# Four graph layers on one core: a GpSimd drain behind every fourth gather

**Profiler page.** The page is one execution under the profiler, slowest core; times in us unless marked ns, Lnnn a source line. Parts: engine busy times, 40 slices in busy tenths (PEclk is TensorE's granted clock), DMA queues, the critical chain, the costliest instruction groups (busy, mean ns, idle before and its releaser), DMA issues. The chain is left out here.

```text
span 10511.7 us, 129336 instructions
## 1 busy us (share of the span) xinstructions
PE 6091.1 (58%) x27369; PEld 4864.3 (46%) x27370; DVE 4113.2 (39%) x9347; ACT 1786.5 (17%) x5309; POOL 5215.9 (50%) x5246
## 2 busy tenths in 40 slices
PE   3567656756675666667456533457854564555454
PEld 2456545644564455456344423345643453444343
DVE  5344434444444444444222523337761223224124
ACT  3222222222222222222332110001210000000000
POOL 2654464455446545645565445530036655655655
PEclk9788877877887788788778865558977787778777
DMA  4332332333233323323322044423312222222322
GB/s 149 108 93 85 98 103 84 99 95 99 85 94 105 91 88 99 104 85 90 93 81 78 28 140 162 148 96 131 114 58 84 86 74 85 86 78 72 88 78 72
DMA packets 423906, 995.27 MB, mean 95 GB/s; under 512 B 124608, under 2 KB 190016, under 8 KB 407360
## 3 DMA queue, kind: packets, MB, share of 16 engines
q0 software_dynamic: 246800, 677.71, 22.2%
q1 hardware_dynamic: 152608, 293.79, 8.5%
q10 hardware_dynamic: 24336, 22.16, 0.6%
HBM read 858.93 MB, written 134.35 MB: 94 GB/s over the span
## 5 line engine op out<-in xcount | busy, mean ns | idle before, releaser
L283 POOL DMA_INDIRECT ring<-node_table,idx x4608 | 4506.5, 978 | 3680.4 <-issue 1662.3
L250 DVE SCALAR_TENSOR_TENSOR S<-iota,block_start,dst_f 128x512 f32<-128x512 f32 x1900 | 1423.5, 749 | 3289.6 <-remote 1866.6
L497 PE MATMUL psAT<-ring,S 128*128 128x256 f32 x7600 | 2022.2, 426 | 1033.8 <-DVE AGG L614 924.9
L321 PE MATMUL psAT<-ring,S 128*128 128x256 f32 x6080 | 1703.0, 442 | 1526.3 <-DVE AGG L365 699.9
L497 PEld LDWEIGHTS psAT<-ring,S 128*128 128x128 f32 x7600 | 1598.2, 216 | 1390.6 <-DVE S L250 732.0
L321 PEld LDWEIGHTS psAT<-ring,S 128*128 128x128 f32 x6080 | 1331.1, 225 | 1893.9 <-issue 980.0
L656 DVE TENSOR_TENSOR ring<-ring,psE 128x256 f32<-128x256 f32 x2560 | 877.0, 416 | 747.3 <-remote 362.6
L566 ACT ACTIVATE ring<-ring 128x256 f32<-128x256 f32 x2560 | 841.2, 407 | 1267.1 <-issue 669.5
L283 POOL DMA_INDIRECT ring<-att_table,idx x512 | 494.1, 965 | 468.0 <-issue 468.0
L438 PE MATMUL psE<-we_stk,stk 128*128 128x256 bf16 x2560 | 427.7, 306 | 318.6 <-DVE ring L656 172.2
L750 PE MATMUL psAT<-shared,S 128*128 128x9 f32 x1520 | 340.1, 363 | 391.8 <-DVE shared L796 301.4
(11 more groups left out here) (304 smaller groups left out, 4785.8 us busy)
## 6 DMA issues: line engine op xcount, KB each, us to landing
stk<-stack_table SPq DMA_DIRECT2D x320, 256.0 KB
ring<-node_table,idx POOLq DMA_INDIRECT x4608
rows_table<-ring SPq DMA_DIRECT2D x64, 1072.0 KB
ring<-rows_table SPq DMA_DIRECT2D x64, 1072.0 KB, 4.9
node_table<-tab ACTq DMA_DIRECT2D x136, 128.0 KB
stack_table<-stk SPq DMA_DIRECT2D x64, 256.0 KB, 2.0
node_table<-tab SPq DMA_DIRECT2D x96, 128.0 KB, 1.7
ring<-att_table,idx POOLq DMA_INDIRECT x512
```

The costliest lines, as they stand in the source:

```text
L250: nc.vector.scalar_tensor_tensor(S[:, 4 * g:4 * g + 4, :], iota[:, :].unsqueeze(1).to_broadcast([P, 4, P]), block_start[:, bass.ds(blk, 1) ...
L283: nc.gpsimd.indirect_dma_start(ring[:, q, 0:gw], None, table, bass.IndirectOffsetOnAxis(ap=idx[:, q:q + 1], axis=0)).then_inc(gathered[q], 16)
L321: ins = nc.tensor.matmul(psA[:, 0:D], S[:, u, :], ring[:, q, 0:D], start=(u == 0), stop=(u == U - 1))
L497: ins = nc.tensor.matmul(psA[:, 0:D], S[:, u, :], ring[:, U * ob + u, 0:D], start=(u == 0), stop=(u == U - 1))
```

**Timings so far.**

- Time, median of 3 runs: 10485.12 us (10456.76 to 10509.34)
- Profiled execution, its own time: 10513.86 us
- Span of the profile: 10511.7 us
- TensorE matmul busy: 6091.1 us (58%)
- GpSimd (POOL) busy: 5215.9 us (50%)
- VectorE (DVE) busy: 4113.2 us (39%)
- ScalarE (ACT) busy: 1786.5 us (17%)
- Granted TensorE clock, mean: 0.783

**Task.**

```python
# layer 0, five rounds (h_in = h + vn[batch])
emsg = relu(h_in[src] + edge_attr @ We[l] + be[l])
agg  = segment_sum(emsg, dst, num_segments=N)
t    = relu((h_in + agg) @ W1[l] + b1[l]) @ W2[l] + b2[l]   # then norm, relu, residual
# layer 1, weighted
agg  = segment_sum(x[src] * edge_weight[:, None], dst, N)
# layer 2, attention over edges
alpha = leaky_relu(a_src[src] + a_dst[dst], 0.2)            # softmax over the edges of a target
out   = segment_sum(h[src] * coef[:, :, None], dst, N)
# layer 3, three rounds
out   = segment_sum((h @ W)[src] * norm[:, None], dst, N) + b
x = layernorm(x + layer(x))                                 # after each of the four
```

**Patch.** Inside the loop over the eight gathers of an octet, GpSimd executes a drain after the fourth and after the eighth gather. Buffers, semaphores and all other engines' instructions stay as they were.

```diff
                         nc.gpsimd.indirect_dma_start(
                             ring[:, q, 0:gw], None, table,
                             bass.IndirectOffsetOnAxis(ap=idx[:, q:q + 1], axis=0)).then_inc(gathered[q], 16)
+                        if q % 4 == 3:
+                            pool.drain()
```

**Effect.** Run time went up by 9.0%.

The kernel with the drains takes 11431.79 us (11423.23 to 11437.67, 8 runs) against 10489.23 us before (10454.73 to 10511.03, 8 runs): a ratio of 1.0899, 95% interval 1.0881 to 1.0917, or 942 us more. The forecast was 10,620 us, in a range that ended at 10,830 us.

What follows compares the result with a forecast made beforehand. It took GpSimd's issue of gathers, partly hidden by waits for free octets, to set the pace: 730 exposed drains at 0.2 us are 146 us, rounded down to 135; 10,485 + 135 = 10,620 us, range 10,480 to 10,830 us.

Steps and rivals of the forecast that it cites:

- the price of a drain: On GpSimd behind gathers: one added drain costs 0.1 to 0.34 us, taken as 0.2 us.
- The exposure: Drains that lengthen the time: 410 of 512 in plain and weighted passes, 320 of 640 in message passes; 730 in all.
- none in the attention pass: Pass over the attention table: 1.7 us per gather, longer than GpSimd needs, so its waits hide the drains; none count.
- the direction: Whole kernel: slower by over 0.5%, chance 0.64; within 0.5% 0.30, faster by over 0.5% 0.06.

**Why the prediction was wrong.**

**Main cause.** GpSimd gathers rows by indirect DMAs, eight to an octet, 64 octets to a pass, in ten passes. A drain on GpSimd waits until the gathers issued before it have landed in SBUF. It ended 0.20 to 0.21 us after the landing of the last gather in all 1,280 cases, with landings between 2.6 and 8.8 us; a second drain directly behind it took 41 ns. So behind every fourth gather GpSimd stands still for 2.77 us in place of 0.30 us, and an octet takes 15.4 us. That is longer than any pass needed per octet before (784 to 930 us for 64 octets, 12.2 to 14.5 us), so all ten passes became GpSimd's and took 976 to 994 us: 1,148 us more in the passes. Outside them 220 us were saved, since less was left to consume behind a pass's last gather, and the kernel took 942 us more in all.

**The step that failed: the price of a drain.** The prediction bounded it by 0.1 us (idle time behind a drain between two array operations) and 0.34 us (plus a gather that takes 1.19 in place of 0.95 us after a wait). Neither row has a drain behind a DMA that is still in flight: the first has an array operation ahead of the drain, the second has no drain. An indirect DMA is not over when GpSimd's instruction is over: GpSimd's 0.95 us only issue it, and the rows landed 2.8 us after its start. The measured price is about 2.4 to 2.5 us (2.77 less 0.30 us in one gap of the timeline); in the usual gap it is 1.81 us to the landing, 0.20 us to the drain's end and 0.73 us to the next start, less the 0.30 us that was there. When a plain wait for the landing stood in place of the drain, the ratio was 1.0619 in place of 1.0899 and the ten passes took 9,690 us in place of 9,845 us, so a wait for the landing without any drain already costs 69% of the loss by the one and 87% by the other; the kernel before was 1.6% slower beside that run, so no finer figure can be given. The Trainium skill, "DMA: Bandwidth & Descriptors", section "Anatomy of one DMA — SWDGE (gpsimd) path", gives a DMA issued by GpSimd a fixed cost of about 2.0 us, most of it the confirmation that the last byte has landed; by its formula a gather of 128 KB is estimated at 2.0 + 0.3 = 2.3 us. The trace has 2.8 us from start to landing, 0.5 us more, and decides.

**The exposure: wrong in form.** The prediction counted 730 of 1,280 drains as exposed, a fixed share in each kind of pass, and none in the attention pass. At a price of 2.47 us that sum would give 730 x 2.47 = 1,800 us, twice the loss. A regular stop is not a share but a floor under the interval per octet: below the pace that the consumers set it is hidden, above it every pass is as long as the floor. The attention pass, where nothing was to show, went from 872 to 984 us, the message passes from about 920 to 985 us, the plain ones from about 800 to 980 us.

**What the prediction did not see: the drains also give time back.** With one drain per octet, so half as many, the kernel ran at a ratio of 0.9400, and with one per two octets at 0.9406: faster than without any. Before, TensorE's drains ended up to 27.8 us after its last recorded matmul, 721 us in sum, and VectorE waited 1866.6 us for releases that no record explains, ahead of its one-hot matrices alone. With four or eight gathers between pauses TensorE's late ends are gone (13 us in sum), with sixteen they are at 440 us; those waits of VectorE fell to none with four, to 324 us with eight and to 1,143 us with sixteen. A wait on the landing of the fourth gather while the eighth is issued, which leaves the gathers unbroken, gave neither (761 us late, ratio 0.9984). So the outcome of 942 us is most likely a net: a floor that costs more, less what these late ends and releases cost before; the two parts were not measured apart. That the forecast had the direction right owes something to luck: its price of a drain was a twelfth of the measured one, and it allowed for no gain.

**TensorE's busy time and clock are not the cause.** Its matmuls on the ring in the weighted and plain passes went from 442 to 555 ns on average and its granted clock over the span from 0.783 to 0.742. With one drain per octet they took 531 ns, at 0.777, in a kernel that was 6% faster; with the change the time follows GpSimd's interval per octet.

**Left open.** Why ends and releases of other engines come late while GpSimd issues gathers without a break is not settled; the runs show only that they come with long unbroken runs and go with pauses that wait for the landing. By an estimate from the DMA packets of the trace before, 40 of the 94 drains of TensorE that end over 1 us late end while no gather is in flight, which is so for about an eighth of the weighted and plain passes; the other 54 end with gathers in flight, so the landings are not the whole of it. A pause of GpSimd that waits for no landing was not tried.

**What to carry to other kernels.**

Before a drain or a wait is put into an engine that issues DMAs, set it against the time from issue to landing, not against the engine's own instruction: here 2.8 us against 0.95 us. Then compare the interval that results per unit of work with the interval that the consumers need; it is a floor, so 15.4 us over 12 to 14.5 us cost 9%, while about 13 us lengthened only the plain and weighted passes, which had needed 12.2 to 13 us. Where waits before the change are put down to releases that no record explains, try a rarer pause as well: here the same drain at half the rate gained 6% over no drain.

**What the runs showed of the hardware that was not expected.**

A drain of GpSimd is a wait for its indirect DMAs: it ended 0.20 us behind the last landing, and took 41 ns with nothing in flight. After it the next gather of the octet started 0.73 us later, against 0.30 us between gathers in a row. In a kernel whose gathers ran unbroken, 14 at a time on average, a quarter of TensorE's longer drains ended over 2.7 us after its last recorded matmul or weight load; at most eight gathers between pauses that wait for the landing brought that to 0.05 us or less.
